# Two-layer decoder on 8 cores: compact queries, scores on 32-row tiles in pairs, two key tiles to a bank, four heads weighed together

## The chip, the cores and the metric

The kernel runs on the 8 cores of one Trainium2 chip. Each core computes two of the 16 batches, with no exchange between cores. The metric is the device time of the slowest core, in microseconds (us). TensorE is the matrix engine, VectorE, ScalarE and GpSimd work on vectors, and SyncE only issues transfers. TensorE reads SBUF and writes PSUM, which has 8 banks of 512 f32 numbers on each of 128 partitions; TensorE's clock has two levels, 1.2 and 2.4 GHz, and the profile gives the granted share of the higher one.

## What is computed

Two decoder layers, for x of 256 tokens by 128 features and a context of 1601 tokens. A layernorm follows each step; softmax attention is `softmax(q k^T / sqrt(d)) v`.

```
x = LN(x + rope(x))            # layer 0: self attention, 16 heads of 8, with biases and output weights
x = LN(x + wide(x, ctx))       # cross attention over 1601 keys, 16 heads of 64
x = LN(x + disha(x))           # a small dense step
x = LN(x + chunked(x))         # layer 1: self attention, 16 heads of 8, q/k/v cut from one product
x = LN(x + cross(x, ctx, ctx)) # cross attention over 1601 keys, 16 heads of 8
x = LN(x + experts(x))         # each token through one of 8 experts, by a router
```

The names rope, wide, chunked and cross are those of the kernel.

## The kernel before

The work is a row of blocks, each with one instruction list for each engine and a barrier between blocks: rope with the wide stage's keys and values beside it, then wide, chunked with the cross stage's keys and values beside it, cross, and the experts. All three stages with heads of 8 run through the function `attention8`.

*Operands.* A head of 8 dimensions takes a slot of 32 rows (`SLOT`): its eight numbers three times, as f16 parts whose products add up to f32 precision, and two rows (from `M_ROW`) that carry minus the row's maximum. Four heads (`HG`) make a group of 128 rows; there are four groups (`NG`) a batch and two batches (`NB`), so eight groups a stage. Keys of a group lie in `KO`. Queries are made compact in `QC` (four heads on 128 rows, 256 columns), and then SyncE spreads them with four transfers a group (`spread_queries`, L568 to L577) to `QZ`, "queries apart", where each head has 128 rows of its own and all but its 32 are zero. GpSimd has zeroed `QZ` before (L1078, L1082). Keys and values of cross are made by `cross_context` (ScalarE L471 and L472, GpSimd L479), some of them beside chunked, the second batch's beside cross.

*A group's work in attention8.* First the maxima: TensorE makes score chunks (`scores`, L902), in cross 32 of 400 keys for one head and 128 queries, in rope and chunked 4 of two times 256; VectorE takes the maximum of each (`maxima`, L1107). The chunks have banks of their own, 0 and 1, in cross also 7. VectorE negates and splits the maxima into `MX` (L1126, L1128), TensorE transposes them (the unit MT, `max_rows`), and VectorE adds them to the queries, head by head (`add_max`, L1132, four additions). Then the main loop over `STEPS`: per step, for one key tile of 128 keys and two heads, TensorE makes the transposed scores (`scoresT`, one product of 512 columns, banks 2 and 3 in turn), ScalarE takes the exp of 512 numbers a partition (`exps`, L1020), and TensorE weighs the values in f32, each head in its own 32 columns of the array (`weigh`, L940, into bank 4), `LAG` steps behind. With 1601 keys there are 13 key tiles and 26 steps, with 256 keys 2 and 4. ScalarE copies the weighed group out (`copy_out`, L1034); the unit FG transposes it and VectorE divides by the sum (L1145, L1148). EO, EW, EL and EN are output weights and layernorm.

*Order.* `units(b, g)` lists what goes between the steps of a group: the next groups' score chunks ("A"), MT, FG, the next batch's operands (X, Q, K, V), and the units beside. Every engine goes through the same list (VectorE with score chunks moved a place ahead, `delayed`) and `share` spreads it over the steps. Each engine works strictly in its own order. A planner (`BankPlan`) gives the units the shared banks 5, 6 and 7 in turn (in cross only 5 and 6), with a full and a free semaphore for each bank. SyncE's list holds the loads, the spreads, and with cross the experts' weights (`also.sync`), which GpSimd cuts into halves.

## Time and profile before

| what | value |
|---|---|
| median of 3 runs | 965.0 us (964.02 to 965.38) |
| the profiled execution, slowest core (core 4) | span 962.2 us |
| spans of the 8 cores in it | 959.9 to 962.2 us |
| TensorE busy | 840.9 us (87%) |
| VectorE, ScalarE, GpSimd busy | 655.2 (68%), 557.2 (58%), 409.0 (43%) us |
| mean granted clock of TensorE, core 4 | 0.942 |

A row of the profile names the line in the kernel, the engine, the operation, the tiles written and read, and the shape. PE is TensorE's products, PEld its loads of weights, DVE VectorE, ACT ScalarE, POOL GpSimd, SPq SyncE's queue. A timeline row is: start, duration, engine, line, operation, shape, number of merged instructions, and in brackets the idle time ahead and who ended it. The duration of a product holds the time until its results have landed; successive products overlap, so their pace is read from the starts.

### The profile page before, as it was taken

To read this page: it belongs to the slowest core of one execution; us is meant where nothing else is said; L and a number is where in the kernel's file an instruction comes from. 1 tells how busy PE (TensorE), PEld (TensorE's weight loads), DVE (VectorE), ACT (ScalarE), POOL (GpSimd) and SP (SyncE) were. 2 spreads that over 40 slices of the span, in tenths; PEclk is the share of its full clock that TensorE was granted. 3 is DMA by queue.
4 is the path that set the end of the run, shared out by engine and by line. 5 is a ranking of instruction groups with operands and counts; after the bars stand their busy time and mean duration, and the time that the engine had idled before them with its cause. 6 is when DMAs were issued, how large, how long until landed. Compare 5 with 4: busy or idle time off the path is not lost. (4 is left out here: it accounts for less than half of the span.)

```text
span 962.2 us, 16134 instructions; the slowest of 8 cores (959.9 to 962.2 us)
## 1 busy us (share of the span) xinstructions
PE 840.9 (87%) x5660; PEld 355.5 (37%) x5660; DVE 655.2 (68%) x1348; ACT 557.2 (58%) x1030; POOL 409.0 (43%) x353
## 2 busy tenths in 40 slices
PE   3688867899999999999998479868999999999796
PEld 2344323344444445444445234312223322222342
DVE  3667866788878887888766677677766666751234
ACT  2245662677777886887662037603665665556594
POOL 4523502566666665666656434220311243100263
PEclk9899987999999999999999779957999999999798
DMA  5100001000000000000000100000100012000000
GB/s 164 46 3 7 25 21 47 1 1 1 1 2 1 1 1 1 1 1 1 2 1 13 34 13 12 2 11 5 27 26 26 2 48 64 1 1 1 1 1 11
DMA packets 17518, 15.14 MB, mean 16 GB/s; under 512 B 4596, under 2 KB 13558, under 8 KB 17438
## 3 DMA queue, kind: packets, MB, share of 16 engines
q1 hardware_dynamic: 14800, 11.65, 4.4%
q10 hardware_dynamic: 2638, 2.46, 0.9%
q8 instruction: 45, 0.74, 0.3%
q14 instruction: 35, 0.29, 0.1%
HBM read 12.27 MB, written 0.26 MB: 13 GB/s over the span
## 5 line engine op out<-in xcount | busy, mean ns | idle before, releaser
L1026 ACT ACTIVATE exps<-banks 128x512 f32<-128x512 f32 (+1 forms) x272 | 160.8, 597 | 158.2 <-PE banks L936 156.0
L1547 POOL TENSOR_TENSOR wide_acc<-wide_acc,exps 128x512 f32<-128x512 f32 (+1 forms) x164 | 208.3, 1270 | 89.8 <-ACT exps L1481 78.3
L1115 DVE TENSOR_REDUCE cross_mpart<-banks 128x1 f32<-128x400 f32 (+1 forms) x256 | 138.2, 571 | 73.0 <-PE banks L913 71.0
L1579 DVE TENSOR_REDUCE wide_mpart<-banks 128x1 f32<-128x400 f32 (+1 forms) x256 | 139.0, 572 | 56.6 <-PE banks L1359 44.3
L1481 ACT ACTIVATE exps<-banks 128x512 f32<-128x512 f32 (+1 forms) x208 | 123.3, 597 | 78.4 <-PE banks L1381 66.8
L1393 PE MATMUL banks<-exps,values 128*64 128x256 f32 (+1 forms) x832 | 136.2, 406 | 0.0
L950 PE MATMUL banks<-exps,values 128*32 128x256 f32 (+1 forms) x832 | 129.8, 392 | 0.2 <-ACT cross_oT L1034 0.2
L1380 PE MATMUL banks<-wide_Q,keys 128*128 128x256 f16 (+1 forms) x416 | 103.9, 276 | 2.6 <-issue 1.8
L1381 PE MATMUL banks<-wide_Q,wide_whole 128*128 128x256 f16 (+1 forms) x416 | 103.5, 276 | 0.0
L1359 PE MATMUL banks<-keys,wide_Q 128*128 128x400 f16 (+1 forms) x256 | 83.7, 356 | 20.2 <-DVE wide_mpart L1579 13.7
L479 POOL TENSOR_TENSOR keys<-cross_raw,cross_hi 128x512 f16<-128x512 f32 (+1 forms) x32 | 30.2, 947 | 150.0 <-ACT cross_hi L472 149.6
L913 PE MATMUL banks<-keys,queries_apart 128*128 128x400 f16 (+1 forms) x256 | 84.4, 367 | 9.3 <-PEq L866 9.0
L936 PE MATMUL banks<-queries_apart,keys 128*128 128x512 f16 (+1 forms) x208 | 80.1, 385 | 2.6 <-DVEq L1139 2.6
L323 DVE TENSOR_TENSOR keys<-banks,keys 64x512 f16<-64x512 f32 (+1 forms) x128 | 73.5, 574 | 12.8 <-ACTq L300 9.8
L299 ACT ACTIVATE keys<-banks 64x512 f16<-64x512 f32 (+1 forms) x128 | 63.8, 498 | 30.5 <-PE banks L271 28.8
L1499 ACT ACTIVATE wide_whole<-keys 64x512 f16<-64x512 f16 (+1 forms) x128 | 68.8, 537 | 6.8 <-PEq L866 4.1
L1393 PEld LDWEIGHTS banks<-exps,values 128*64 128x64 f32 (+1 forms) x832 | 41.4, 135 | 43.8 <-issue 40.4
L950 PEld LDWEIGHTS banks<-exps,values 128*32 128x32 f32 (+1 forms) x832 | 30.0, 108 | 73.5 <-ACT exps L1026 38.9
L913 PEld LDWEIGHTS banks<-keys,queries_apart 128*128 128x128 f16 x256 | 21.2, 98 | 88.9 <-DVE cross_mpart L1115 66.9
L1359 PEld LDWEIGHTS banks<-keys,wide_Q 128*128 128x128 f16 x256 | 22.3, 98 | 84.1 <-DVE wide_mpart L1579 54.5
L1380 PEld LDWEIGHTS banks<-wide_Q,keys 128*128 128x128 f16 (+1 forms) x416 | 41.6, 100 | 28.1 <-issue 11.2
L280 PE MATMUL banks<-wide_wv_parts,contextT 128*128 128x512 f16 (+1 forms) x156 | 43.7, 391 | 5.1 <-DVEq L1151 2.2
(231 smaller groups left out, 1205.3 us busy)
## 6 DMA issues: line engine op xcount, KB each, us to landing
moe_whole<-in_moe_w SPq DMA_DIRECT2D x16, 256.0 KB, 3.0
wide_whole<-in_ctx ACTq DMA_DIRECT2D x1, 768.0 KB
wide_whole<-in_ctx SPq DMA_DIRECT2D x1, 768.0 KB
wide_whole<-in_wide_wk ACTq DMA_DIRECT2D x1, 512.0 KB, 3.9
wide_whole<-in_wide_wv ACTq DMA_DIRECT2D x1, 512.0 KB, 7.0
queries_apart<-room SPq DMA_DIRECT2D x32, 16.0 KB, 1.8
room<-in_wide_wq SPq DMA_DIRECT2D x1, 512.0 KB, 3.5
wide_wo<-in_wide_wo SPq DMA_DIRECT2D x1, 512.0 KB, 3.9
```

The source lines that it names most:

```text
L913: last = nc.tensor.matmul(out[:, 0:z - a], QZ[:, par, 4 * g + j, t * 128:t * 128 + 128], KO[:, par, g, a:z], start=True, stop=True, skip_g ...
L936: nc.tensor.matmul(psB[0:kn[kt], i], KO[:, par, g, kt * 128:kt * 128 + kn[kt]], QZ[:, par, 4 * g + 2 * i:4 * g + 2 * i + 2, :], start=True ...
L950: last = nc.tensor.matmul(psO[j * SLOT:(j + 1) * SLOT, 0:S], VA[0:kn[kt], par, kt, 4 * g + j, :], P[0:kn[kt], (g * STEPS + s) % 8, j % 2, ...
L1026: nc.scalar.activation(P[0:kn[kt], (g * STEPS + s) % 8].rearrange("p j q -> p (j q)"), psB[0:kn[kt], s % 2], ACT.Exp, scale=SCALE).then_in ...
L1115: nc.vector.tensor_reduce(mpart[:, t, j, part:part + 1], k.ps[:, score_banks[ch % AB], 0:cuts[part + 1] - cuts[part]], AX.X, ALU.max).then ...
L1359: nc.tensor.matmul(k.ps[:, SCORE_BANKS[ch % AB], 0:z - a], Q1[:, p % 4, i, t * 128:t * 128 + 128], K1[:, p % 4, i, a:z], start=True, stop= ...
L1380: nc.tensor.matmul(out, K1[:, p % 4, i, ks], Q1[:, p % 4, i, :], start=True, stop=False, skip_group_check=True)
L1381: last = nc.tensor.matmul(out, K2[:, p % 2, i, ks], Q2[:, p % 4, i, :], start=False, stop=True, skip_group_check=True)
L1393: last = nc.tensor.matmul(psO[i * DQ:(i + 1) * DQ, 0:S], V[0:kn[t], t, (2 * p + i) * DQ:(2 * p + i + 1) * DQ], P[0:kn[t], (p * KT + t) % 8 ...
L1481: nc.scalar.activation(P[0:kn[t], (p * KT + t) % 8].rearrange("k i q -> k (i q)"), psB[0:kn[t], (p * KT + t) % 2], ACT.Exp, scale=SCALE).t ...
L1547: nc.gpsimd.tensor_tensor(out[0:kn[t]], out[0:kn[t]], exps_of(p, t)[0:kn[t]], ALU.add).then_inc(p_summed, 1)
L1579: nc.vector.tensor_reduce(mpart[:, t, 1 - i, part:part + 1], k.ps[:, SCORE_BANKS[ch % AB], 0:cuts[part + 1] - cuts[part]], AX.X, ALU.max). ...
```

## The change

- Queries stay compact. `QZ`, its zeroing, the spreading transfers and their semaphores are gone; `QC` has room for two batches and a stage's half of its own.
- Score chunks come in pairs, two heads at once: each product has only its head's 32 rows, and each writes a bank of its own. The pair takes two of the shared banks 5 to 7, in the planner's turn; there are no score banks any more, in cross as in the others.
- A step of the main loop now has two key tiles and two heads: four products of 256 columns on 32 rows, the two key tiles of a head side by side in that head's bank (0 to 3). One exp covers two banks, 1024 numbers a partition. `STEPS` is 14 with 13 key tiles and 2 with 2.
- Weighing comes every second step, for two key tiles and all four heads: 8 calls in a row (16 instructions, as f32 products count twice).
- The four additions of the maxima are one. SyncE starts the load of the second context, and the experts' weights, without spreads ahead. In `units`, FG stands later in rope and chunked, and VectorE's list is reordered by `just_ahead`.

```diff
-    q_ld = [sem(f"queries_spread{g}") for g in range(1 if chunked else NG)]
-    def spread_queries(sp, n, g):
-
-        sp.wait_ge(qc_ready, (n + 1) * 2 if chunked else n * NG + g + 1)
-        for j in range(HG):
-            r = slice(j * SLOT, (j + 1) * SLOT)
-            if chunked:
-                to, src = QZ[r, n % 2].rearrange("r (g j) q -> r g j q", j=HG)[:, :, j], QC[r]
-            else:
-                to, src = QZ[r, n % 2, 4 * g + j], QC[r, g]
-            sp.dma_start(to, src).then_inc(q_ld[g], 16)
-        pe.wait_ge(q_ld[0 if chunked else g], (n + 1) * 64)
+        pe.wait_ge(qc_ready, (n + 1) * 2 if chunked else n * NG + g + 1)
...
-    STEPS = 2 * KT
-    LAG = 3 if cross else 2
+    PT = (KT + 1) // 2
+    STEPS = 2 * PT
-    CA = HG * QT * 4 if cross else HG
-    score_banks = SCORE_BANKS + (SHARED_BANKS[2],) if cross else SCORE_BANKS
-    AB = len(score_banks)
-    back = [AB if i >= AB else CA - max(j for j in range(CA) if j % AB == i) + i for i in range(CA)]
-    banks = (0, 1) if cross else (0, 1, 2)
+    CA = HG * QT * 4 // 2 if cross else HG // 2
+    banks = (0, 1, 2)
     STEP, EXTRA, MT_DELAY = (CA // 4, CA // 4, 3) if cross else (CA, CA, 0)
     ends = [[], [("EL",)], [], [("EN",)]] if cross else [[], [("EO",)], [("EW",)], [("EN",)]]
-    NO_BANK = ("EL", "EN", "A")
+    NO_BANK = ("EL", "EN")
...
-            u.insert(max((len(u) + 1) // 2, len(u) if last else 0), ("FG", g))
+            u.insert(max((len(u) + 1) // 2 if cross else (3 * len(u) + 3) // 4, len(u) if last else 0), ("FG", g))
...
-        return mixed(delayed(u) if ahead else u, besides[1 + b * NG + g])
-
-    def bank_uses(b, us):
-
-        return [(beside.phase, *u[1]) if u[0] == "beside" else (kind, b, u) for u in us
-                if u[0] not in NO_BANK and not (u[0] == "beside" and u[1][1][0] in "WZ")]
+        u = mixed(u, besides[1 + b * NG + g])
+        return just_ahead(u) if ahead else u
+
+    def pair(G, at):
+
+        return [("pair", G, at, e) for e in range(2)]
+
+    def bank_uses(b, us, G=0):
+
+        uses = []
+        for u in us:
+            if u[0] == "A":
+                uses += [(kind, None, v) for v in pair(G + u[1], u[2])]
+            elif u[0] == "beside" and u[1][1][0] not in "WZ":
+                uses.append((beside.phase, *u[1]))
+            elif u[0] != "beside" and u[0] not in NO_BANK:
+                uses.append((kind, b, u))
+        return uses
...
-        psB, psO = k.ps[:, TURNED_BANKS[0]:TURNED_BANKS[1] + 1], k.ps[:, WEIGHED_BANK]
-        x, P, QZ, MX, KO, VA = k.x, k.P, k.QZ, k.MX, made.KO, made.VA
+        psB, psO = k.ps[:, 0:HEAD_BANKS], k.ps[:, WEIGHED_BANK]
+        P = k.P[:].rearrange("p (a j) i q -> p a j (i q)", j=2)
+        x, QC, MX, KO, VA = k.x, made.QC, k.MX, made.KO, made.VA
...
-                for b in range(int(prologue_made), NB):
-                    if rope and b == 0:
-                        sp.wait_ge(k.apart_set, 1)
-                    if chunked and b == 1:
-                        sp.wait_ge(k.apart_set, 2)
-                    for g in range(made.groups):
-                        made.spread(sp, b, g)
-                        if also and b:
-                            also.sync(sp, g)
-                    if beside and beside.after_sync and b == 0:
-                        beside.after_sync(sp)
+                if beside and beside.after_sync:
+                    beside.after_sync(sp)
                 if beside and beside.last:
                     made.wait_made(sp)
                     beside.made.load(sp)
-                    sp.wait_ge(t_full, NG * STEPS)
-                    for g in range(beside.made.groups):
-                        beside.made.spread(sp, 0, g)
                 if also:
-                    for n in range(NG, 2 * NG):
+                    for n in range(2 * NG):
                         also.sync(sp, n)
...
+                def scores(G, g, par, at, setup_at):
+
+                    if at == 0:
                         made.scores_wait(pe, setup_at + 1, g)
-                    if due(n + 1 - back[ch]):
-                        pe.wait_ge(s_free, n + 1 - back[ch])
-                    out = k.ps[:, score_banks[ch % AB]]
+                    uses = pair(G, at)
+                    for u in uses:
+                        begin(pe, None, u)
                     if cross:
-                        j, t, part = ch // 8, ch // 4 % 2, ch % 4
-                        a, z = cuts[part], cuts[part + 1]
-                        last = nc.tensor.matmul(out[:, 0:z - a], QZ[:, par, 4 * g + j, t * 128:t * 128 + 128], KO[:, par, g, a:z],
-                                                start=True, stop=True, skip_group_check=True)
+                        for e, u in enumerate(uses):
+                            j, t, part = chunk_of(at, e)
+                            a, z, r = cuts[part], cuts[part + 1], slice(j * SLOT, (j + 1) * SLOT)
+                            nc.tensor.matmul(M(None, u)[:, 0:z - a], QC[r, par, g, t * 128:t * 128 + 128], KO[r, par, g, a:z],
+                                             start=True, stop=True, skip_group_check=True).then_inc(filled(None, u), 1)
                     else:
                         for t in range(QT):
-                            last = nc.tensor.matmul(out[:, t * S:t * S + S], QZ[:, par, 4 * g + ch, t * 128:t * 128 + 128],
-                                                    KO[:, par, g, :], start=True, stop=True, skip_group_check=True)
-                    last.then_inc(s_full, 1)
+                            for e, u in enumerate(uses):
+                                r = slice((2 * at + e) * SLOT, (2 * at + e + 1) * SLOT)
+                                last = nc.tensor.matmul(M(None, u)[:, t * S:t * S + S], QC[r, par, g, t * 128:t * 128 + 128],
+                                                        KO[r, par, g, :], start=True, stop=True, skip_group_check=True)
+                                if t == QT - 1:
+                                    last.then_inc(filled(None, u), 1)
...
                 def scoresT(b, G, g, par, s):
 
-                    n, kt, i = G * STEPS + s, s // 2, s % 2
+                    n = G * STEPS + s
                     if s == 0:
                         after(pe, b if g else b - 1, ("MT", (g - 1) % 4))
                     if due(n - 1):
                         pe.wait_ge(e_done, n - 1)
-                    nc.tensor.matmul(psB[0:kn[kt], i], KO[:, par, g, kt * 128:kt * 128 + kn[kt]],
-                                     QZ[:, par, 4 * g + 2 * i:4 * g + 2 * i + 2, :],
-                                     start=True, stop=True, skip_group_check=True).then_inc(t_full, 1)
-
-                def weigh(b, G, g, par, s):
-
-                    n, kt, i = G * STEPS + s, s // 2, s % 2
-                    if s == 0:
+                    for kt in tiles_of(s):
+                        for j in (2 * (s % 2), 2 * (s % 2) + 1):
+                            r = slice(j * SLOT, (j + 1) * SLOT)
+                            last = nc.tensor.matmul(psB[0:kn[kt], j, kt % 2 * S:kt % 2 * S + S], KO[r, par, g, kt * 128:kt * 128 + kn[kt]],
+                                                    QC[r, par, g, :], start=True, stop=True, skip_group_check=True)
+                    last.then_inc(t_full, 1)
+
+                def weigh(b, G, g, par, kp):
+
+                    if kp == 0:
                         if due(G):
                             pe.wait_ge(ot_ready, G)
                         if g == 0:
                             after(pe, b - 1, made.last_values)
-                    pe.wait_ge(e_done, n + 1)
-                    for j in (2 * i, 2 * i + 1):
-                        last = nc.tensor.matmul(psO[j * SLOT:(j + 1) * SLOT, 0:S],
-                                                VA[0:kn[kt], par, kt, 4 * g + j, :], P[0:kn[kt], (g * STEPS + s) % 8, j % 2, :],
-                                                start=(kt == 0), stop=(kt == KT - 1), skip_group_check=True)
+                    pe.wait_ge(e_done, G * STEPS + 2 * kp + 2)
+                    for kt in tiles_of(2 * kp):
+                        for j in range(HG):
+                            last = nc.tensor.matmul(psO[j * SLOT:(j + 1) * SLOT, 0:S], VA[0:kn[kt], par, kt, 4 * g + j, :],
+                                                    P[0:kn[kt], (G * STEPS + 2 * kp + j // 2) % 4, j % 2, kt % 2 * S:kt % 2 * S + S],
+                                                    start=(kt == 0), stop=(kt == KT - 1), skip_group_check=True)
                     last.then_inc(pv_done, 1)
...
                         for s in range(STEPS):
+                            if s % 2 and s > 1:
+                                weigh(b, b * 4 + g, g, par, s // 2 - 1)
+                            elif s % 2 and g:
+                                weigh(b, b * 4 + g - 1, g - 1, par, PT - 1)
+                            elif s % 2 and b:
+                                weigh(b - 1, b * 4 - 1, 3, 1 - par, PT - 1)
                             scoresT(b, b * 4 + g, g, par, s)
-                            if s >= LAG:
-                                weigh(b, b * 4 + g, g, par, s - LAG)
-                            elif g:
-                                weigh(b, b * 4 + g - 1, g - 1, par, STEPS - LAG + s)
-                            elif b:
-                                weigh(b - 1, b * 4 - 1, 3, 1 - par, STEPS - LAG + s)
                             for u in share(us, s):
                                 unit(b, par, u, g)
 
...
                 def exps(G, g, s):
-                    n, kt = G * STEPS + s, s // 2
+                    n, ts = G * STEPS + s, tiles_of(s)
+                    rows, width = kn[ts[-1]], len(ts) * S
                     act.wait_ge(t_full, n + 1)
-                    if due(n - 7):
-                        act.wait_ge(pv_done, n - 7)
-                    nc.scalar.activation(P[0:kn[kt], (g * STEPS + s) % 8].rearrange("p j q -> p (j q)"), psB[0:kn[kt], s % 2],
+                    if due(G * PT + s // 2 - 1):
+                        act.wait_ge(pv_done, G * PT + s // 2 - 1)
+                    nc.scalar.activation(P[0:rows, n % 4, :, 0:width], psB[0:rows, 2 * (s % 2):2 * (s % 2) + 2, 0:width],
                                          ACT.Exp, scale=SCALE).then_inc(e_done, 1)
...
                         for s in range(STEPS):
+                            if s == 1 and not (b == 0 and g == 0):
+                                copy_out(b, b * 4 + g, g)
                             exps(b * 4 + g, g, s)
-                            if s == LAG - 1 and not (b == 0 and g == 0):
-                                copy_out(b, b * 4 + g, g)
...
-                    nc.gpsimd.memset(QZ[:], 0.0).then_inc(k.apart_set, 1)
                     nc.gpsimd.memset(k.minus_half[:], -0.5)
                     pool.drain()
-                if chunked:
-                    nc.gpsimd.memset(QZ[:, 1], 0.0).then_inc(k.apart_set, 1)
...
-                    for j in range(HG):
-                        r = slice(j * SLOT, (j + 1) * SLOT)
-                        nc.vector.tensor_tensor(QZ[r, par, 4 * g + j, :], M(b, u)[r, 0:S // 2].bitcast(F16),
-                                                QZ[r, par, 4 * g + j, :], ALU.add)
+                    nc.vector.tensor_tensor(QC[:, par, g, :], M(b, u)[:, 0:S // 2].bitcast(F16), QC[:, par, g, :], ALU.add)
```

## Rows read from the trace of the kernel before

**Rows 1.** The page: busy us, share of the span and instructions of each engine.

```profile
PE 840.9 (87%) x5660; PEld 355.5 (37%) x5660; DVE 655.2 (68%) x1348; ACT 557.2 (58%) x1030; POOL 409.0 (43%) x353
```

**Rows 2.** Stretches: us; PE, PEld, DVE, ACT, POOL busy (count); clock; DMA, GB/s.

```profile
637.00:655.40 18.40, 15.34 (x34) 3.30 (x32) 17.20 (x39) 0.00 (x0) 5.70 (x2) 0.50 0.00 0
...
788.00:816.00 28.00, 28.00 (x165) 7.60 (x164) 19.37 (x42) 15.21 (x27) 12.24 (x14) 1.00 0.26 76
...
593.00:599.40 6.40, 6.29 (x40) 2.59 (x41) 4.24 (x12) 5.06 (x11) 2.14 (x4) 1.00 0.00 1
...
88.40:98.40 10.00, 9.40 (x51) 4.27 (x49) 8.11 (x20) 6.27 (x12) 2.92 (x5) 1.00 0.03 6
```

**Rows 3.** Timeline (start, duration, engine, line): cross, first transposed scores, three copies.

```profile
655.41 0.61 PE L936 MATMUL banks<-queries_apart,keys 128*128 128x512 f16 x1 [1.31 <-DVEq L1139]
...
816.41 0.38 ACT L1034 ACTIVATE cross_oT<-banks 128x256 f32<-128x256 f32 x1
...
845.01 0.38 ACT L1034 ACTIVATE cross_oT<-banks 128x256 f32<-128x256 f32 x1
...
895.33 0.38 ACT L1034 ACTIVATE cross_oT<-banks 128x256 f32<-128x256 f32 x1 [1.33 <-PE banks L950]
```

**Rows 4.** Timeline of one step of the cross stage, second batch.

```profile
821.32 0.62 PE L950 MATMUL banks<-exps,values 128*32 128x256 f32 x4
821.42 0.60 ACT L1026 ACTIVATE exps<-banks 128x512 f32<-128x512 f32 x1 [0.45 <-PE banks L936]
...
821.88 0.34 PE L913 MATMUL banks<-keys,queries_apart 128*128 128x400 f16 x1
...
822.05 0.38 PE L936 MATMUL banks<-queries_apart,keys 128*128 128x512 f16 x1
...
822.36 0.63 PE L950 MATMUL banks<-exps,values 128*32 128x256 f32 x4
```

**Rows 5.** Timeline, end of the chunked stage: weighing of two successive steps.

```profile
622.24 0.64 PE L950 MATMUL banks<-exps,room 128*32 128x256 f32 x8
```

**Rows 6.** Timeline, products of 128 columns in the values of cross.

```profile
615.75 0.84 PE L459 MATMUL banks<-cross_wv_parts,contextT 128*128 128x128 f16 x12
```

**Rows 7.** Timeline, the prologue of cross: VectorE's 32 maxima.

```profile
637.33 15.49 DVE L1115 TENSOR_REDUCE cross_mpart<-banks 128x1 f32<-128x400 f32 x32 [4.99 <-PE banks L913]
```

**Rows 8.** Timeline of VectorE's other work for one cross group.

```profile
834.96 0.19 DVE L1123 TENSOR_REDUCE cross_mfull<-cross_mpart 128x8 f32<-128x32 f32 x1
...
839.09 1.18 DVE L1137 TENSOR_TENSOR queries_apart<-banks,queries_apart 32x256 f16<-32x256 f16 x4
...
842.68 0.29 DVE L1148 TENSOR_TENSOR cross_O<-banks,cross_rsum 128x32 f32<-128x32 f32 x2
```

**Rows 9.** Timeline of ScalarE: the two halves of one key chunk.

```profile
611.61 0.69 ACT L471 ACTIVATE cross_raw<-banks,cross_bk 128x512 f32<-128x512 f32 x1 [0.71 <-PE banks L454]
...
612.20 0.77 ACT L472 ACTIVATE cross_hi<-banks,cross_lob,cross_lo 128x512 f16<-128x512 f32 x1
```

**Rows 10.** Timeline, the seam between the chunked and the cross block.

```profile
625.90 10.07 SPq L577 DMA_DIRECT2D queries_apart<-cross_QC  x16
...
631.75 0.60 DVE L1166 TENSOR_SCALAR x<-chunked_y,chunked_mv,chunked_rstd 128x128 f32<-128x128 f32 x2
...
636.80 15.15 PE L913 MATMUL banks<-keys,queries_apart 128*128 128x400 f16 x32 [9.01 <-PEq L866]
```

**Rows 11.** Timeline, the start of the chunked block.

```profile
541.19 3.52 POOL L1082 MEMSET queries_apart<- 128x4096 f16 x1 [1.01 <-POOLq L1338]
...
544.63 5.65 POOL L441 MEMSET values<- 128x6656 f32 x1
544.79 5.54 DVE L1126 TENSOR_SCALAR minus_max<-chunked_mfull 128x8 f16<-128x8 f32 x1
```

**Rows 12.** Timeline of the rope block's start: GpSimd and TensorE.

```profile
21.52 0.72 POOL L650 TENSOR_TENSOR room<-room 128x256 f32<-128x256 f32 x1 [11.90 <-DVEq L693]
...
39.62 1.21 PE L917 MATMUL banks<-room,queries_apart 128*128 128x256 f16 x4 [3.82 <-DVE rope_mfull L1118]
```

97 lines of the change are left out of this document (47 added, 50 removed).

## The prediction

> **What bounds the kernel now.** I read the views in this order: the page, the stretches by stage, one step of the long stage in the timeline, and then the seams between blocks. The page shows TensorE busy for 87% of the span, against 68% for VectorE and 58% for ScalarE [rows 1]. The wide attention and the experts are not edited. What the change can reach is the rope stage, the chunked stage, the cross stage, and the seams before chunked and cross. The cross stage is the largest: its first transposed scores start at 655.4 and its last weighed output is copied at 895.3, which is 240 us for eight head groups [rows 3]. In it TensorE is busy in 28.0 of 28.0 us of a group of the second batch, VectorE in 19.4, ScalarE in 15.2, and the granted clock is 1.00 [rows 2].
>
> One step of that stage shows what TensorE does with its time [rows 4]. From the start of one weighing to the next is 1.04 us: 0.55 us for weighing, 0.17 for one score chunk, 0.31 for the transposed scores. ScalarE has waited 0.45 us for TensorE before its exp. Twenty-six such steps and six more chunks make 26 x 1.04 + 6 x 0.17 = 28.1 us, and the copies of two successive groups stand 28.6 us apart [rows 3]. So TensorE alone sets this stage. The reader should see that 512 columns at 2.4 GHz are 0.213 us, so 0.31 us for transposed scores carries 0.10 of hand-over to the narrow weighing, and that two heads weighed in 0.55 us leave half of the array's columns idle.
>
> **The change, part by part.**
>
> *Weighing four heads at once.* The change issues the four heads of a key tile one after the other, each in its own 32 columns. The trace already holds such a case: at the end of the chunked stage two steps, heads 0 and 1 and then 2 and 3, run with nothing between, and the eight instructions take 0.64 us, where four of them in the cross stage take 0.62 [rows 5, 4]. So the second pair is free. Two key tiles cost 2 x 0.43 + 0.13 of hand-over = 1.0 us instead of 4 x 0.55 = 2.2. A group falls from 14.3 us to 6 x 1.0 + 0.56 = 6.6.
>
> *Scores and transposed scores on 32 rows.* No row of before shows tiles that share the array by rows. If two run together, a pair of chunks takes 0.17 us and four 256-wide transposed products take 0.21. If they run in turn, 0.33 and 0.43. Per group that is 2.7 to 5.3 us (16 pairs) and 2.8 to 5.6 us (13 key tiles), against 5.4 and 8.1 now. I take the lower end, since column tiles do share [rows 5]. Twice as many weight loads are needed. Twelve loads with 128-column products pass in 0.84 us [rows 6], so a load costs at most 0.06 us and stays under a pair's 0.107 us. With two transposes TensorE then needs 12.7 to 18 us of a group's 28: it stops being the bound.
>
> *What is late next: VectorE.* Its 32 maxima stay. Back to back they pass at 0.48 us each, 15.5 us for 32 [rows 7]. To them come six short instructions of 0.19 to 0.29 us for the negated maxima and the division [rows 8], 1.5 us with their drains, and the addition of the maxima. The change makes one addition of four, which now take 1.18 us [rows 8]; at their pace it is 0.3, plus 0.1 of drain. Sum: 17.4 us a group. From above it is bounded by the 19.4 us busy now less 0.9 [rows 2]. The first batch adds a query and part of the values, and I count 19.
>
> *And ScalarE's chain.* A copy of 256 numbers takes 0.38 us [rows 3] and an exp of 512 0.60 [rows 4], so 1024 should take 0.60 + 2 x 0.21 = 1.02. Per group that is 12 x 1.02 + 2 x 0.60 = 13.4 us instead of 15.6. But an exp of the odd step waits for the weighing ahead of it: end of an exp, 1.0 us weighing, 0.2 transposed scores with 0.2 until they land, 0.15 of semaphores, 1.02 of exp = 2.6 us for two key tiles. Six of these, 1.6 for the last tile and 0.5 for the copy give 17.7 us. In the first batch ScalarE also makes the keys, some 1.35 us a full chunk [rows 9], 4.8 us a group: 13.4 + 4.8 + 0.4 = 18.6 of its own work.
>
> *The three shared banks.* Score pairs leave banks 0, 1 and 7 of their own and take turns with every other product on banks 5 to 7. This adds a wait: TensorE stands before a pair until VectorE has freed both banks, or until ScalarE has read the keys that lie in one. Behind it on TensorE's queue are the transposed scores and the weighing, and ScalarE's exps wait for these. No row of before has this coupling. The nearest is a chunked group, where no engine is saturated by its own work and the busiest of ScalarE and VectorE has 5.06 of 6.40 us [rows 2]. I add 2.5 us over the floor in the second batch and 4.5 in the first. The bounds are zero and the ratio 6.40/5.06 (4.8 us on 18).
>
> Cross stage: first group 23.5 + 2.5 at the low clock (it has it now as well), three of 23.5, three of 20.5, the last without maxima 18: 26 + 70.5 + 61.5 + 18 = 176 us instead of 240, **-64**. With no margin (19 and 17.7) it would be -91; with the whole ratio (24 and 22.5), -56.
>
> The Trainium skill (TensorEngine Tiling (Array Packing), PSUM Bottleneck) says that tiling speeds up TensorE but not the emptying of PSUM. The 0.48 us of a maximum, which no part of the change touches, agrees. Its Key Properties section has a change of tiling mode drain the array, which speaks against small tiles; the 0.10 and 0.13 us of hand-over above are what a change costs here, and two key tiles now have two such changes instead of eight, so the sum is the same by either.
>
> *Rope and chunked stages.* Per group TensorE loses about 2.2 us of array time (weighing 2.2 to 1.0, scores 0.85 to 0.43, transposed scores 1.25 to 0.55), VectorE 0.9 us. A rope group of 10.0 us has TensorE at 9.4 and VectorE at 8.1; a chunked one of 6.4 us has 6.3 and 4.2 [rows 2]. Other products lie between, so I count about 1 us for each of seven rope groups and 5 us for chunked, less 2 for more time at the low clock: **-10** (0 to -20).
>
> *Seams.* Before the cross block SyncE issues 16 spreading transfers that last from 625.9 to 636.0; VectorE's last work ends at 632.35, and the next block starts at 636.8 [rows 10]. Without them the block ends with VectorE: 632.4 + 0.4, **-4.0**. At the start of chunked, GpSimd zeroes the apart queries for 3.5 us, then the values for 5.65, and VectorE's tiny L1126, begun during the second, takes 5.54 us and ends with it [rows 11]. Without the first, the second ends 3.5 us sooner: **-3.5**. The zeroing of the values then runs beside the maxima, as it does at the start of cross, where these keep 0.48 us [rows 7].
>
> *Prologue of cross.* The 32 maxima run at clock 0.50 [rows 2]. A pair waits for the first bank of the last pair, then needs about 0.5 us at this clock while VectorE has 0.48 of work: about 0.1 lost a pair, **+1.5** (0 to +7 if rows run in turn).
>
> *At nothing.* The memset of all queries at the start: GpSimd stands idle 11.9 us after it until VectorE hands over the first rotated queries [rows 12]. If that cover were gone it would have cost its own length, about twice the 3.5 us of its half. The first spreads: TensorE's wait in the first score chunks, 3.8 us, is for VectorE and not for queries [rows 12]. SyncE's load of the second context moves ahead of 16 spreads of rope, and the experts' weights lose theirs; both lists are gated by what other engines free, and their data is used by later steps than the spreads fed.
>
> **Sum.** -64 - 10 - 4 - 3.5 + 1.5 = -80. From the profiled 962.2 us: 882. The median of runs is 2.8 us above that span: **885 us**.
>
> **Rivals.**
> 1. *The shared banks cost more* (in-order TensorE held by a key chunk that ScalarE reads late). For: three engines over 80%, three banks. Against: pairs are made well ahead of need. Groups at 28 and 24.5: cross 206, total 915.
> 2. *Rows take turns.* TensorE has 18 us a group and the chain 3.0 us for two tiles; groups near 26 and 22.5, the last 20: cross 194, prologue +7, total 909.
> 3. *Floors are reached.* Cross -91, rope and chunked -18: 850.
> 4. *The clock falls.* It was 0.50 in the prologue, with score chunks alone one per 0.48 us [rows 2, 7], and 1.00 in the groups with all steps. If thinner work brings it down in cross, 12.7 us of array work become 25, with the keys 30: cross 218 and no gain in rope and chunked: 937.
> 5. *Slower.* Rows in turn and the low clock together: (5.3 + 5.6 + 5.6) x 2 + 1 = 34 us a group, 39 with keys, against 28.6 and 32; +42 in cross, the prologue taking back the seams: about 1007. It decides only once a group needs over 14 us of array time at 2.4 GHz and the clock stays down. 
>
> **Chances.** Forecast 0.50, first rival 0.17, second 0.12, third 0.12, fourth 0.05, fifth 0.04. The range 850 to 922 takes in the first three rivals; outside are the fourth, the fifth and the tails of the others. A measurement of this kernel can tell about 0.2% (2 us) from no change. Faster 0.94, same 0.02, slower 0.04.
>
> **What would show it.** In the profile after: eight-fold weighing at about 1.0 us for two full tiles; pairs of chunks ending together; copies of successive cross groups 20 to 24 us apart; VectorE the busiest engine there with under 3 us idle a group; exps of 1.02 us; no gap behind SyncE before cross; L1126's successor at about 2 us. The prediction is wrong if TensorE waits long for shared banks, or if the granted clock in cross leaves 1.00.

## The result, and the profile after

The changed kernel takes 1001.75 us (median of 4 runs, 997.74 to 1020.66) against 965.19 for the kernel before on the same chip: ratio 1.0364, 95% interval 1.034 to 1.0387. It is 3.6% slower; 885 was forecast. Here and below the times are medians of all runs of a kernel, while the ratios, and the differences taken from them, leave out the runs in which the cores of a die ran in a slower state (here the one of 1020.66). The page of the profiled execution, with the busy line and the clock line in 40 slices:

```profile
span 998.8 us, 16443 instructions; the slowest of 8 cores (991.7 to 998.8 us)
PE 786.5 (79%) x5932; PEld 346.6 (35%) x5932; DVE 622.3 (62%) x1276; ACT 537.6 (54%) x902; POOL 398.6 (40%) x351
...
PEclk9777785899999999999998768675676876555599
```

Every engine has less busy time than before [rows 1], and none is near 100%. What has changed is the clock line: 5 to 8 tenths in rope, chunked and cross, where before it was 9 in most slices:

```profile
PEclk9899987999999999999999779957999999999798
```

The line of the copies of weighed groups gives the stages (instances, shortest/median/longest ns, first and last start), before and then after:

```profile
L1034 ACT ACTIVATE rope_oT<-banks x8: 383/384/392, 63.3 to 131.1; 128x256 f32<-128x256 f32 x8
L1034 ACT ACTIVATE chunked_oT<-banks x8: 383/393/393, 571.2 to 623.0; 128x256 f32<-128x256 f32 x8
L1034 ACT ACTIVATE cross_oT<-banks x8: 383/383/384, 691.9 to 895.3; 128x256 f32<-128x256 f32 x8
```

```profile
L1038 ACT ACTIVATE rope_oT<-banks x8: 383/383/384, 71.3 to 149.1; 128x256 f32<-128x256 f32 x8
L1038 ACT ACTIVATE chunked_oT<-banks x8: 383/383/383, 596.7 to 653.4; 128x256 f32<-128x256 f32 x8
L1038 ACT ACTIVATE cross_oT<-banks x8: 383/383/383, 725.1 to 931.8; 128x256 f32<-128x256 f32 x8
```

From the last copy of one block to the last copy of the next, before and after: rope (from the start) 131.1 and 149.1, wide 390.0 and 390.4 (its last copy starts at 521.1 and 539.5), chunked 101.9 and 113.9, cross 272.3 and 278.4, the rest 66.9 and 67.0. So rope lost 18 us, chunked 12 and cross 6, where I had forecast gains in all three. Stretches of cross, by engine (busy us, instances, granted clock, DMA share, GB/s): a group of the first batch and two of the second, the counterparts of [rows 2].

```profile
core 6: us, PE busy (x) PEld busy (x) DVE busy (x) ACT busy (x) POOL busy (x), PEclk, DMA share, GB/s
790.40:821.30 30.90, 23.49 (x223) 8.30 (x221) 19.70 (x44) 17.81 (x23) 7.19 (x9) 0.83 0.06 18
850.00:882.20 32.20, 23.83 (x196) 7.32 (x192) 19.27 (x46) 13.41 (x15) 4.18 (x5) 0.50 0.00 1
882.20:908.00 25.80, 22.06 (x184) 6.94 (x184) 13.51 (x32) 13.20 (x15) 0.00 (x0) 0.50 0.00 1
```

At the low clock for whole groups, TensorE still has gaps, and VectorE is idle 40 to 48% of the time and ScalarE 49 to 58%. The instructions themselves are what the change said. At the high clock (timeline, the columns of [rows 4]):

```profile
786.32 0.34 PE L911 MATMUL banks<-keys,halves 32*128 32x400 f16 x2
...
786.59 1.07 PE L954 MATMUL banks<-exps,values 128*32 128x256 f32 x16
...
788.26 0.39 PE L940 MATMUL banks<-halves,keys 32*128 32x256 f16 x4
...
788.91 1.02 ACT L1030 ACTIVATE exps<-banks 128x1024 f32<-128x1024 f32 x1
```

A pair of chunks lands in 0.34 us, the duration of a single chunk before [rows 4], so row tiles do run together; weighing two tiles for four heads takes 1.07 us and the wide exp 1.02. In the second batch of cross, at the low clock:

```profile
886.47 1.94 ACT L1030 ACTIVATE exps<-banks 128x1024 f32<-128x1024 f32 x2 [1.78 <-PE banks L940]
...
887.22 0.52 PE L911 MATMUL banks<-keys,halves 32*128 32x400 f16 x2 [0.45 <-DVE cross_mpart L1115]
...
887.67 1.93 PE L954 MATMUL banks<-exps,values 128*32 128x256 f32 x16
887.75 1.06 DVE L1115 TENSOR_REDUCE cross_mpart<-banks 128x1 f32<-128x400 f32 x2 [0.19 <-PE banks L911]
...
889.54 0.63 PE L940 MATMUL banks<-halves,keys 32*128 32x256 f16 x8
...
890.18 1.94 ACT L1030 ACTIVATE exps<-banks 128x1024 f32<-128x1024 f32 x2 [1.78 <-PE banks L940]
```

Two key tiles take 890.18 - 886.47 = 3.71 us. The weighing takes 1.93 us, the transposed scores come behind it, and ScalarE waits 1.78 us for them each time. Last, the seams and the prologue of cross:

```profile
564.49 1.93 DVE L1126 TENSOR_SCALAR minus_max<-chunked_mfull 128x8 f16<-128x8 f32 x1
...
662.18 0.60 DVE L1163 TENSOR_SCALAR x<-chunked_y,chunked_mv,chunked_rstd 128x128 f32<-128x128 f32 x2
...
663.45 0.51 PE L911 MATMUL banks<-keys,halves 32*128 32x400 f16 x2 [5.23 <-PEq L876]
...
665.22 1.06 DVE L1115 TENSOR_REDUCE cross_mpart<-banks 128x1 f32<-128x400 f32 x2 [0.19 <-PE banks L911]
666.47 1.06 DVE L1115 TENSOR_REDUCE cross_mpart<-banks 128x1 f32<-128x400 f32 x2 [0.19 <-PE banks L911]
```

Both seam gains arrived: L1126 takes 1.93 us instead of 5.54 [rows 11], and cross starts 1.3 us after VectorE's last work begins (663.45 - 662.18) instead of 5.05 (636.80 - 631.75) [rows 10]. In the prologue of cross a pair takes 1.25 us: 1.06 for its two maxima and 0.19 idle.

### The profile page after: what moved, and what is told of

It reads as the page before. It is cut to its first block and busy times, and to the rows that moved or that the text cites. A ratio compares the mean times of both kernels' runs of the same rounds, so it can differ in the third digit from the quotient of the medians.

```text
span 998.8 us, 16443 instructions; the slowest of 8 cores (991.7 to 998.8 us)
## 1 busy us (share of the span) xinstructions
PE 786.5 (79%) x5932; PEld 346.6 (35%) x5932; DVE 622.3 (62%) x1276; ACT 537.6 (54%) x902; POOL 398.6 (40%) x351
## 5 line engine op out<-in xcount | busy, mean ns | idle before, releaser
L1030 ACT ACTIVATE exps<-banks 128x1024 f32<-128x1024 f32 (+1 forms) x144 | 137.4, 974 | 177.0 <-PE banks L940 175.1
L1115 DVE TENSOR_REDUCE cross_mpart<-banks 128x1 f32<-128x400 f32 (+1 forms) x256 | 135.2, 570 | 85.9 <-PE banks L911 85.2
L1476 ACT ACTIVATE exps<-banks 128x512 f32<-128x512 f32 (+1 forms) x208 | 123.3, 597 | 78.8 <-PE banks L1376 67.6
L911 PE MATMUL banks<-keys,halves 32*128 32x400 f16 (+1 forms) x256 | 59.1, 452 | 62.8 <-DVE cross_mpart L1115 45.2
L954 PE MATMUL banks<-exps,values 128*32 128x256 f32 (+1 forms) x832 | 88.8, 564 | 7.5 <-ACT exps L1030 7.4
L1388 PEld LDWEIGHTS banks<-exps,values 128*64 128x64 f32 (+1 forms) x832 | 41.4, 135 | 43.8 <-issue 40.0
L289 PE MATMUL banks<-wide_wv_parts,contextT 128*128 128x512 f16 (+1 forms) x156 | 47.8, 421 | 4.9 <-DVE room L684 2.7
L1375 PEld LDWEIGHTS banks<-wide_Q,keys 128*128 128x128 f16 (+1 forms) x416 | 41.6, 100 | 27.9 <-issue 11.3
L911 PEld LDWEIGHTS banks<-keys,halves 32*128 32x128 f16 x256 | 15.7, 103 | 98.7 <-issue 46.1
L280 PE MATMUL banks<-contextT,wide_wk_parts 128*128 128x512 f16 x192 | 46.8, 355 | 2.1 <-DVE room L716 1.8
L940 PE MATMUL banks<-halves,keys 32*128 32x256 f16 (+1 forms) x416 | 46.9, 366 | 0.8 <-DVEq L1136 0.8
```

The lines of the kernel that those rows point to most:

```text
L911: nc.tensor.matmul(M(None, u)[:, 0:z - a], QC[r, par, g, t * 128:t * 128 + 128], KO[r, par, g, a:z], start=True, stop=True, skip_group_che ...
L954: last = nc.tensor.matmul(psO[j * SLOT:(j + 1) * SLOT, 0:S], VA[0:kn[kt], par, kt, 4 * g + j, :], P[0:kn[kt], (G * STEPS + 2 * kp + j // 2 ...
L1030: nc.scalar.activation(P[0:rows, n % 4, :, 0:width], psB[0:rows, 2 * (s % 2):2 * (s % 2) + 2, 0:width], ACT.Exp, scale=SCALE).then_inc(e_d ...
L1115: nc.vector.tensor_reduce(mpart[:, t, j, part:part + 1], M(None, u)[:, 0:cuts[part + 1] - cuts[part]], AX.X, ALU.max).then_inc(freed(None, ...
L1375: nc.tensor.matmul(out, K1[:, p % 4, i, ks], Q1[:, p % 4, i, :], start=True, stop=False, skip_group_check=True)
L1388: last = nc.tensor.matmul(psO[i * DQ:(i + 1) * DQ, 0:S], V[0:kn[t], t, (2 * p + i) * DQ:(2 * p + i + 1) * DQ], P[0:kn[t], (p * KT + t) % 8 ...
```

## The experiments

Two theories to begin with. Theory 1: the low clock is the cause. Theory 2: the chain of weighing, transposed scores and exp, and the turn on three shared banks, cost this at any clock.

**Added work on 128 rows, and on 32.** In `e1_fill`, four products that nobody reads go into the free half of the weighing bank in each step of a group but the second and third (in rope and chunked, which have two steps, only in the first); in `e3_fill32` the same four have 32 rows. The added products carry the start mark, which begins the weighed sum of that bank anew, so the weighed outputs of the three small-head stages are others in these two runs and in `e4_both` below.

```diff
+                def fill(g, par, s):
+                    for i in range(4):
+                        nc.tensor.matmul(psO[:, S:2 * S], KO[:, par, g, 0:128], QC[:, par, g, :],
+                                         start=True, stop=True, skip_group_check=True)
...
+                            if s > 2:
+                                fill(g, par, s)
                             scoresT(b, b * 4 + g, g, par, s)
+                            if s == 0:
+                                fill(g, par, s)
```

`e3_fill32` has `KO[0:32, ...]` and `QC[0:32, ...]` instead.

> The changed kernel with idle work added: in each step of a head group but the second and third, four products of 128 rows, 128 columns and 256 numbers, into the unused half of the weighing bank, read by nobody. They only keep TensorE busy. Theory 1 (the clock): the changed kernel is slow because TensorE is granted 0.50 in most of rope, chunked and cross; with this work it keeps 1.00, two key tiles go from 3.7 to 4.0 us to 2.6 plus 0.43 of added work in the chain, a cross group takes 20 to 24 us and the whole 895 to 930 us. Theory 2 (the chain of weighing, transposed scores and exp, and the three shared banks, cost this at any clock): the added work makes it longer still, 1005 to 1030 us, whatever the clock shows.

> As the run with four added products a step, but each of them with 32 rows instead of 128: as long in time and columns, a quarter of the array's rows. If the clock follows how much of the time TensorE streams, it does what the 128-row work does (895 to 930 us by theory 1). If it follows how much of the array is used, the small products count little, the clock stays at 0.50 in cross and the time is 990 to 1040 us. Theory 2: 1005 to 1030 as with 128 rows.

Measured: 993.39 us on 128 rows, ratio to before 1.0287 (1.0268 to 1.0305); 1032.33 us on 32 rows, ratio 1.0683 (1.0661 to 1.0706). The clock lines of the two pages, 128 rows first:

```profile
PEclk9779795999999999999999578875898989889799
```

```profile
PEclk9768696999999999999997565755576766656598
```

Work of the same length gives most of the clock back in cross on 128 rows and does not on 32. The time fell by only some 7 us, outside the range of either theory, so neither stands alone. Where the clock was high, `e1_fill` shows the chain:

```profile
890.47 2.06 ACT L1040 ACTIVATE exps<-banks 128x1024 f32<-128x1024 f32 x2 [1.00 <-PE banks L940]
...
891.62 1.07 PE L960 MATMUL banks<-exps,values 128*32 128x256 f32 x16
...
892.62 0.61 PE L947 MATMUL banks<-halves,keys 128*128 128x256 f16 x4
...
893.17 0.39 PE L940 MATMUL banks<-halves,keys 32*128 32x256 f16 x4
...
893.60 2.06 ACT L1040 ACTIVATE exps<-banks 128x1024 f32<-128x1024 f32 x2 [1.08 <-PE banks L940]
```

Two key tiles take 893.60 - 890.47 = 3.13 us, of which the added work holds 893.17 - 892.62 = 0.55. Without it the chain is 2.6 us, the forecast's number.

**The order of weighing and transposed scores.** `e2_order` issues `scoresT` of an odd step ahead of `weigh`; `e4_both` has this and four added products of 128 rows in each step but the second to the fourth, `e7_order_fill2` this and two in the same steps (with a start mark on the very first of a stage only).

```diff
+                            scoresT(b, b * 4 + g, g, par, s)
                             if s % 2 and s > 1:
                                 weigh(b, b * 4 + g, g, par, s // 2 - 1)
...
-                            scoresT(b, b * 4 + g, g, par, s)
```

> The changed kernel with the transposed scores of an odd step issued ahead of the weighing instead of behind it, so that the exp of that step no longer waits for the weighing; nothing is added. Theory 1 (the clock): TensorE's work is as thin as before, the clock stays low in most of the stage, and only the part of ScalarE's idle time that the weighing made goes: 975 to 1000 us; if TensorE, no longer held by the chain, becomes dense enough to get its clock back, 890 to 930. Theory 2 (the chain): ScalarE's exps follow each other, two key tiles take what VectorE's maxima need, 2.6 us, at the low clock too, and the time falls to 900 to 930 with the granted clock still at 0.50.

> Both edits: transposed scores ahead of the weighing, and four added products of 128 rows in each step but the second to the fourth. Theory 1: the clock stays at 1.00 and the added work lies beside ScalarE's exps, so this is the fastest of the four, 870 to 910 us. Theory 2 (chain alone): as with the order alone, 900 to 930, and no better for the added work.

> The order edit with two added products of 128 rows a step instead of four. At the high clock two key tiles with four added products a step took 3.2 us with TensorE busy throughout; two fewer a step are 0.4 less a pair of tiles. If TensorE's own length is what held that run, this one is faster at the high clock but has it for less of the time: 975 to 1000 us. If the clock stays up with the smaller dose as well, 930 to 960.

Measured: 995.19 (ratio 1.0308, 1.0292 to 1.0325), 1007.25 (1.0429, 1.041 to 1.0447) and 1010.34 us (1.0459, 1.0438 to 1.0481). The chain's order is worth some 5 us. Added work in this order costs more than the clock that it buys (0.87 with four products, 0.83 with two, 0.80 with none, on the slowest core): both expectations of a gain were wrong.

**The rows of the products.** `e5_rows128` is the changed kernel with chunks and transposed scores on all 128 rows; `e6_rows128_order` has the order edit as well, `e8_rows128T_order` has it and 128 rows in the transposed scores alone. A product on all 128 rows sums the four heads of its group, so the outputs of the three small-head stages are others in these three runs; in the first two each maximum is also subtracted by a quarter (-0.25 for -1.0, not shown in the diff).

```diff
-   QC[r, par, g, t * 128:t * 128 + 128], KO[r, par, g, a:z]
+   QC[:, par, g, t * 128:t * 128 + 128], KO[:, par, g, a:z]
...
-   KO[r, par, g, kt * 128:kt * 128 + kn[kt]], QC[r, par, g, :]
+   KO[:, par, g, kt * 128:kt * 128 + kn[kt]], QC[:, par, g, :]
```

> The changed kernel with the score chunks and the transposed scores on all 128 rows, so that each head's product sums the four heads of its group (every output of the three small-head stages is another one; the instructions, their columns and the traffic are the same, and the maxima are subtracted a quarter each so that the sums stay finite). Two chunks then take turns: 0.33 us a pair instead of 0.34 cold-free concurrent 0.17, and four transposed products 0.43 instead of 0.21, so TensorE has 5 us more of array time a group. Theory 1a (the clock follows the rows in use: 128-row added work kept it up in more of the span than 32-row added work of the same length did): the clock stays near 1.00 in cross, a group takes 21 to 25 us, and the whole is 890 to 935 us although TensorE has more to do. Theory 1b (the clock follows busy time alone) and theory 2 (the chain): the longer products are in the chain, 1000 to 1030 us.

> The run on 128 rows with the transposed scores of an odd step ahead of the weighing. Theory 1a: the clock stays up and the weighing is off ScalarE's chain: 870 to 915 us, faster than the run on 128 rows alone by 10 to 25. Theory 2: 960 to 1000, the same small gain of 6 us that the order gave the changed kernel.

> The order edit with only the transposed scores on 128 rows (the exps are then of the four heads' sum; the chunks for the maxima stay as pairs of 32 rows). If rows in use keep the clock, half of the products on 128 rows give part of it: granted clock of the whole between the 0.82 of the order edit and that of the run with both on 128 rows, and a time between the two, 920 to 975 us. If chunks and transposed scores do not matter to the clock, 995 to 1010.

Measured: 962.0 us for `e5_rows128`, ratio 0.9966 (0.9951 to 0.9982), 38 us faster than the changed kernel although its products now take turns: a pair of chunks lasts 0.50 us at the high clock instead of 0.34.

```profile
825.03 0.50 PE L911 MATMUL banks<-keys,halves 128*128 128x400 f16 x2
```

With the order edit the ratio is 0.9903 (0.9879 to 0.9926), 956 us: the order is again worth 6 us, as theory 2 had it, and not 10 to 25; with 128 rows in the transposed scores alone 968.59 us, ratio 1.0036 (1.0019 to 1.0053), between 995 and 956. The direction is that of theory 1a (the clock follows the rows in use), the size is not: 890 to 935 was expected. As the values differ too, these runs alone do not settle it; `e12_four_rows32` below takes the rows by themselves. Copies, stretches of cross and waits (us in total, times, longest) of `e5_rows128`:

```profile
L1038 ACT ACTIVATE rope_oT<-banks x8: 384/384/385, 72.5 to 145.2; 128x256 f32<-128x256 f32 x8
L1038 ACT ACTIVATE chunked_oT<-banks x8: 382/384/385, 592.9 to 645.8; 128x256 f32<-128x256 f32 x8
L1038 ACT ACTIVATE cross_oT<-banks x8: 378/384/385, 711.6 to 891.3; 128x256 f32<-128x256 f32 x8
```

```profile
739.50:769.80 30.30, 24.32 (x232) 12.46 (x231) 20.23 (x44) 18.02 (x24) 7.24 (x9) 1.00 0.06 18
...
853.40:873.40 20.00, 18.49 (x186) 9.63 (x186) 13.89 (x32) 13.14 (x16) 0.00 (x0) 1.00 0.01 2
```

```profile
ACT exps L1030 <- PE banks L940: 41.2, 37, 4.6
...
PE banks L911 <- DVE cross_mpart L1115: 9.7, 21, 1.7
...
PE banks L911 <- DVE values L507: 5.0, 4, 1.6
```

With a clock of 1.00 a first-batch group takes 30.3 us, and no engine has over 24.3 of work in it. TensorE stands before a pair of chunks until VectorE has emptied a shared bank, and ScalarE waits up to 4.6 us for what is queued behind. A group of the second batch without other units takes 20.0. That is theory 2's part, and the next runs take it by itself.

**One part alone, from the other side.** `e9_four` is the kernel before with only the four heads of a key tile weighed together, in every second step. `e11_four_two` weighs two key tiles at once in every fourth. `e10_four_shared` is `e9_four` with the score chunks, still single and on 128 rows, on the three shared banks.

```diff
@@ e9_four, in weigh
+                    if s % 2 == 0:
+                        return
-                    if s == 0:
+                    if s == 1:
...
-                    for j in (2 * i, 2 * i + 1):
+                    for j in range(HG):
...
-                         P[0:kn[kt], (g * STEPS + s) % 8, j % 2, :],
+                         P[0:kn[kt], (g * STEPS + s - 1 + j // 2) % 8, j % 2, :],
...
-                    last.then_inc(pv_done, 1)
+                    last.then_inc(pv_done, 2)
@@ e10_four_shared, beside that
-    banks = (0, 1) if cross else (0, 1, 2)
+    banks = (0, 1, 2)
...
-                    if due(n + 1 - back[ch]):
-                        pe.wait_ge(s_free, n + 1 - back[ch])
-                    out = k.ps[:, score_banks[ch % AB]]
+                    u = ("chunk", G, ch)
+                    begin(pe, None, u)
+                    out = M(None, u)
```

> The kernel before with one part of the change alone: the four heads of a key tile are weighed one after the other in every second step, instead of two heads in each. Score banks of their own, 128-row chunks and transposed scores, 512-wide exps and the spread queries stay. By my sum eight such instructions for one key tile cost what two heads cost now, 0.62 us, so TensorE has 13 x 0.55 = 7 us less a cross group (28.6 to about 22) and VectorE with 20 to 22 is near. If the 32-row products and the shared banks are what spoils the change (theories 1a and 2): clock stays at 1.00 in cross, 905 to 925 us. If thinner TensorE work of any kind lets the clock fall: 935 to 975.

> The run before this one with the second part added: the score chunks, one at a time and still on 128 rows, leave banks 0, 1 and 7 of their own and take turns on banks 5 to 7 with all other products. If the in-order coupling through three shared banks costs what the 128-row run shows in its groups (27 to 30 us where no engine has over 21 of work), this run is 25 to 60 us slower than the one before it, 940 to 975, most of it in the cross groups of the first batch and in rope, with the clock mostly up. If banks do not matter: within 5 us of it.

> The kernel before, weighing the four heads of two key tiles at once in every fourth step (sixteen instructions, 1.07 us in the changed kernel) instead of four in each step. TensorE has one hand-over less per two tiles than with one tile at a time: 1 us less a cross group if it is still the bound, 900 to 925 us; if ScalarE then waits for longer bursts of weighing, 920 to 945.

Measured: `e9_four` 903.23 us, ratio 0.935 (0.9324 to 0.9376); `e11_four_two` 915.18, ratio 0.9476 (0.9451 to 0.9501); `e10_four_shared` 944.91, ratio 0.9785 (0.9764 to 0.9807). The first part alone gains 63 us and beats both kernels. Weighing two key tiles at once costs 12 us against it, where a gain of 1 us a cross group was expected. `e9_four` came out just below its range of 905 to 925. The shared banks alone cost 42. Copies and one stretch of `e9_four`, the counterpart of the second-batch group of [rows 2]:

```profile
L1036 ACT ACTIVATE rope_oT<-banks x8: 385/386/393, 61.9 to 133.4; 128x256 f32<-128x256 f32 x8
L1036 ACT ACTIVATE chunked_oT<-banks x8: 385/393/460, 573.2 to 616.3; 128x256 f32<-128x256 f32 x8
L1036 ACT ACTIVATE cross_oT<-banks x8: 385/385/386, 678.4 to 837.0; 128x256 f32<-128x256 f32 x8
```

```profile
776.30:798.50 22.20, 20.93 (x167) 6.73 (x167) 20.31 (x49) 14.95 (x28) 4.19 (x5) 1.00 0.01 1
```

TensorE fell from 28 us a group to 20.9 and VectorE has 20.3: the two are level. Of `e10_four_shared`, the copies:

```profile
L1037 ACT ACTIVATE rope_oT<-banks x8: 385/385/394, 69.0 to 149.4; 128x256 f32<-128x256 f32 x8
L1037 ACT ACTIVATE chunked_oT<-banks x8: 385/393/394, 596.7 to 643.8; 128x256 f32<-128x256 f32 x8
L1037 ACT ACTIVATE cross_oT<-banks x8: 385/385/386, 708.0 to 877.0; 128x256 f32<-128x256 f32 x8
```

Rope is 16.0 us longer than in `e9_four` (149.4 against 133.4), chunked 10.4 (104.1 against 93.7) and cross 12.5 (233.2 against 220.7), 39 of the 40 us between the two profiled spans. The loss is largest where the engines do many different units. Its waits between the rope copies, and the first line's counterpart in `e9_four`:

```profile
ACT exps L1029 <- PE banks L937: 15.5, 10, 5.0
...
PE banks L601 <- DVEq L1155: 6.6, 3, 3.5
```

```profile
ACT exps L1028 <- PE banks L936: 6.1, 5, 3.5
```

TensorE waits 6.6 us in three places for a bank that holds the transposed output of a group, which VectorE divides and frees (L1155) only after the maxima and keys that stand ahead in its own list. `e9_four` waits for the same step of VectorE as well, 4.4 us, there ahead of other products. The exps, queued behind on TensorE, wait 15.5 us instead of 6.1, and these 9.4 us are about the 8.9 that the stretch between the rope copies is longer (80.4 against 71.5). The other 7.1 us of rope lie ahead of its first copy and were not divided. The clock is the same between the copies, 0.94 and 0.93.

**Rows alone.** `e12_four_rows32` is `e9_four` with each chunk on the 32 rows of its head and the transposed scores on the 64 of their two heads. The rest of the 128 rows were zeros.

```diff
-   QZ[:, par, 4 * g + j, t * 128:t * 128 + 128], KO[:, par, g, a:z]
+   QZ[r, par, 4 * g + j, t * 128:t * 128 + 128], KO[r, par, g, a:z]
...
-   KO[:, par, g, kt * 128:kt * 128 + kn[kt]], QZ[:, par, 4 * g + 2 * i:4 * g + 2 * i + 2, :]
+   KO[r, par, g, kt * 128:kt * 128 + kn[kt]], QZ[r, par, 4 * g + 2 * i:4 * g + 2 * i + 2, :]
```

> The run that weighs four heads a key tile in the kernel before, with fewer rows of the array in its other products: each score chunk takes the 32 rows of its head and the transposed scores the 64 rows of their two heads, where both took 128 rows of which the rest were zeros. The result, the number of instructions, their columns, the banks, the waits and the transfers are the same, and no product runs beside another that did not before. If the granted clock follows the rows in use (theory 1a), it falls in cross, rope and chunked (0.93 over the span to 0.85 or less) and the time rises from 903 to 930 to 1000 us. If the clock follows TensorE's busy time alone, or if 32-row products cost the change their time in another way (pairs that land late, more weight loads), this run stays within 5 us of 903.

Measured: 1084.15 us, ratio 1.1217 (1.1198 to 1.1236): some 180 us slower than `e9_four` for the same instructions, beyond the range that I had given. The clock line, and the stretch that answers to the one of `e9_four` above:

```profile
PEclk9768969999999999999766655555555555555797
```

```profile
921.20:962.60 41.40, 41.40 (x167) 8.27 (x165) 20.96 (x48) 15.90 (x27) 4.19 (x5) 0.50 0.00 1
```

The same 167 products take 41.4 us instead of 20.9. TensorE is busy in every microsecond of the stretch, and the clock stays at 0.50. So being busy does not bring the high clock back here, and the rows in use do. The Trainium skill (TensorE: Matmul & The Clock Gate, What's actually happening) describes the clock as set by how busy TensorE has been; this stretch is busy throughout at 0.50, and here the measurement decides.

Three limits of this. Products on 32 and on 64 rows were changed together, so the runs do not tell whether the number of rows counts, or that a product uses only a part of the array's rows at all. In rope, where many products of 128 rows lie between, the clock between the copies hardly fell (0.91 against 0.93). And 128 rows alone do not hold the clock: in the prologue before, with nothing but 128-row chunks and TensorE busy 15.3 of 18.4 us, it was 0.50 [rows 2].

## Why the prediction was wrong, point by point

The way from before to after, by the ratios: 965.2 before, -62.7 for weighing four heads (`e9_four`), +42.0 for the shared banks (`e10_four_shared`), +17.5 for pairs, two tiles to a bank, the wide exp, its chain and the compact queries, with the seams' gain in it (`e5_rows128` against `e10_four_shared`), and +38.4 for the 32 rows (changed kernel against `e5_rows128`), which is what the clock costs less what running together gives back. These are 1000.4.

- *Weighing four heads at once: right.* Forecast 1.0 us for two tiles, measured 1.07. Alone it takes cross from 272.3 to 220.7 us.
- *Rows run together: right.* The pair takes 0.34 us, as one chunk does. *The wide exp: right*, 1.02 us. *ScalarE's chain: right at the high clock*, 2.6 us for two tiles.
- *The clock: the step that failed first.* I dismissed the fall, in rival 5, with "a clock that low raises the array's share, and the groups with TensorE busy 94 to 100% were granted 1.00 [rows 2]", and gave rival 4 a chance of 0.05. Those groups were busy with 128-row products; the change made most of them 32-row ones, and `e12_four_rows32` shows that 100% busy with such products stays at 0.50. It costs 38 us, most of them in cross, where the profiled spans differ by 33 (245.5 in `e5_rows128`, 278.4 after). Rival 4 priced a group at 25 to 30; it is 25.8 without other units and 32.2 with them.
- *The three shared banks: the second.* I took a margin of 2.5 and 4.5 us a group in cross and none in rope and chunked, for which I forecast -10. By `e10_four_shared` the banks cost 12.5 us in cross, within the 27 us that the margin came to there (-64 against -91), and 26 in rope and chunked. The mechanism was named (in-order TensorE held before a pair, the exps behind it), but I looked for it only where VectorE was near its limit. In the longest of the three waits in rope VectorE had 2.5 us of other units ahead of the one that frees the bank (0.69 for maxima, 0.39 for their negation, 1.40 for keys).
- *The groups of cross: mis-sized even at the high clock.* In `e5_rows128`, with the clock at 0.94 to 1.00, the first batch's groups take 27.9, 30.3 and 29.3 us, where 23.5 was forecast, and the second's 27.1, 27.2 and 20.0, where 20.5 was; the last takes 17.9 against 18. No engine has over 24.3 us of work in any of the first six. How much of the excess is TensorE's work in turns on 128 rows, which the changed kernel does not have, and how much the shared banks, stays open.
- *VectorE late next, 17.4 us a group:* in the second batch it has 19.3 us busy in the group from 850.0 to 882.2, layernorm with it, and 16.9 of these are 33 maxima (15.5 were counted for 32), so the term was of about the right size. (The 13.5 of the next group hold only 23 maxima.) But it is the bound beside TensorE only in `e9_four`, not in the changed kernel.
- *Seams: right.* -3.8 and -3.6 where -4.0 and -3.5 were forecast. *Prologue of cross: mis-sized.* +1.5 forecast; 16 pairs, one per 1.25 us, take 19.8 against 15.5 [rows 7], so +4.3.
- *Rival 5* came to 1007, near the time measured, by another way: its rows in turn did not happen.
- The remaining 17 us were not divided further. The weighing ahead of the transposed scores is 6 of them (`e6_rows128_order`); weighing two key tiles at once cost 12 in the kernel before (`e11_four_two`), and whether it costs that here was not tried.

The time after is thus a gain of 63 us, against which the changes made with it cost 98 us, and the page shows the trace of each: the clock line, ScalarE's waits for L940, and the longer rope stage.

## What to carry to other kernels

Test the part that shortens the bounding engine by itself: here it is 6.5% faster with a few lines changed, and the other parts, made to give it more room, took 98 us back. When products are packed onto fewer rows, read the granted clock and not the busy share, since a TensorE that is busy at 0.50 can lose more than the packing gives. Before products lose banks of their own, ask for each unit that would share them how long its reader is away with other work, since everything behind it on TensorE waits that long.

## What the runs showed of the hardware that was not expected

- Zeros on 96 rows of the chunks and 64 of the transposed scores are worth their time: leaving them out turned 903 us into 1084, with the granted clock at 0.76 instead of 0.93 over the slowest core's span.
- Added products of equal length raised the clock on 128 rows (0.89) and did not on 32 (0.81, against 0.82 without; medians of the cores).
- Products with the start mark into columns 256 to 511 of a bank changed a sum that was running in columns 0 to 255 of the same bank (relative difference of the outputs 0.18 in `e1_fill` and 0.17 in `e4_both`); the unmarked ones of `e7_order_fill2`, two a step instead of four, did not. The Trainium skill (PSUM — Partial Sum Buffer, PSUM: the matmul accumulator) says that the mark clears the written state of a whole zero region; these runs agree.
